# First attention of a two-layer network: loop written out, four buffers for copied probabilities, transposes ahead of products, output copies on VectorE

### What is the reference?

```python
num_remain = max(min(Sq, MIN_REMAIN), Sq - int(Sq * MASK_OUT))   # 128
_, draft_indices = jax.lax.top_k(draft, num_remain)
mask = jnp.full((B, H, Sq, Sq), neg, dtype)
mask = mask.at[b_idx, h_idx, s_idx, draft_indices].set(0.0)
mask = jnp.where(causal_future[None, None, :, :], neg, mask)
scores = jnp.einsum('bhqd,bhkd->bhqk', qr, kr) / np.sqrt(HD).astype(np.float32) + mask
attn = jax.nn.softmax(scores, axis=-1)
out = jnp.einsum('bhqk,bhkd->bhqd', attn, v)
```

### What does the change do?

- The loop over turns is replaced by all 96 steps written out on each engine; indices that were computed in registers become constants. SyncE's loop over pairs of groups is written out too.
- `pT` has four buffers in place of two. The semaphores `pT_out` and `attended` are one each and count chunks through the kernel. The two banks of `ps_t` stay.
- TensorE's step transposes chunk 2 ahead of the product of chunk 0, and chunk 3 ahead of the product of chunk 1.
- The copy of `ps_o` to `o_all` leaves ScalarE. VectorE makes it, one step later, between `below` and `finish`.

```diff
+    PT = 4
-        pT = m.sbuf("pT", [P, 2, R0 * P])
+        pT = m.sbuf("pT", [P, PT, R0 * P])
-        pT_out = m.sems("pT_out")
-        attended = m.sems("attended")
+        pT_out = m.sem("pT_out")
+        attended = m.sem("attended")
...
-            for u in range(-AHEAD, 0):
-                run(0, u, False)
-            with eng.Fori(0, TURNS - 1) as ii:
-                for u in range(UNITS):
-                    run(ii, u, False)
-            for u in range(UNITS):
-                run(TURNS - 1, u, True)
+        def turns(step, behind=0):
+            def at(n):
+                return (n // UNITS, n % UNITS) if 0 <= n < TURNS * UNITS else None
+            for n in range(-AHEAD, TURNS * UNITS + behind):
+                def has(stage, ahead):
+                    unit = at(n + ahead)
                     if unit:
                         stage(*unit)
+                step(has, lambda ahead: at(n + ahead), n % UNITS)
...
TensorE:
-                    pe.wait_ge(pT_out[bank], after(c))
+                    if n >= 2:
+                        pe.wait_ge(pT_out, n - 1)
...
-                    pe.wait_ge(pT_out[bank], after(c + 1))
+                    pe.wait_ge(pT_out, n + 1)
...
-                    last.then_inc(attended[bank], 1)
+                    last.then_inc(attended, 1)
...
                 has(turn(0), 0)
                 has(turn(1), 0)
                 has(scores, 9)
+                has(turn(2), 0)
                 has(attend(0), 0)
-                has(turn(2), 0)
+                has(turn(3), 0)
                 has(attend(1), 0)
-                has(turn(3), 0)
                 has(attend(2), 0)
                 has(attend(3), 0)
VectorE:
+            def output(ii, u):
+                chunks, i = CHUNKS[u % KINDS], ii * IN_TURN + u // KINDS
+                n, _, _ = chunk(ii, u, len(chunks) - 1)
+                dve.wait_ge(attended, n + 1)
+                first, last = chunks[0][0], chunks[-1][0]
+                nc.vector.tensor_copy(o_all[:, i, first:last + 1, :].rearrange("p t n -> p (t n)"),
+                                     ps_o[:, 0:(last - first + 1) * R0 * HD0]).then_inc(scaled, 1)
             def step(has, at, u):
                 has(below, 2)
+                has(output, -1)
                 has(finish, 1)
ScalarE:
-                    act.wait_ge(attended[bank], after(c))
-                    nc.scalar.activation(pT[:, bank, :], ps_t[:, bank, :], ACT.Copy).then_inc(pT_out[bank], 1)
+                    if n >= PT:
+                        act.wait_ge(attended, n - PT + 1)
+                    nc.scalar.activation(pT[:, n % PT, :], ps_t[:, bank, :], ACT.Copy).then_inc(pT_out, 1)
-            def output(ii, u):
...
-                nc.scalar.activation(o_all[:, i, first:last + 1, :].rearrange("p t n -> p (t n)"),
-                                     ps_o[:, 0:(last - first + 1) * R0 * HD0], ACT.Copy).then_inc(scaled, 1)
-                has(output, 0)
```

More of the change, by code:

```diff
@@ L641, in chunk @@
         def chunk(ii, u, x):
[L643 to L655, removed]
+            n = ii * IN_TURN * PER_GROUP + u // KINDS * PER_GROUP + sum(len(CHUNKS[k]) for k in range(u % KINDS)) + x
+            return n, n % 2, n // 2
+        def turns(step, behind=0):
+            def at(n):
+                return (n // UNITS, n % UNITS) if 0 <= n < TURNS * UNITS else None
+            for n in range(-AHEAD, TURNS * UNITS + behind):
                 def has(stage, ahead):
-                    unit = at(ahead)
+                    unit = at(n + ahead)
                     if unit:
                         stage(*unit)
-                step(has, at, u)
-            for u in range(-AHEAD, 0):
-                run(0, u, False)
-            with eng.Fori(0, TURNS - 1) as ii:
-                for u in range(UNITS):
-                    run(ii, u, False)
-            for u in range(UNITS):
-                run(TURNS - 1, u, True)
+                step(has, lambda ahead: at(n + ahead), n % UNITS)
         @block.sync
         def _(sp):
[L673 to L677, removed]
+            for i in range(2, GROUPS):
+                sp.wait_ge(scored, 2 * KINDS * (i - 1))
+                load_heads(sp, q_dram, k_dram, qT, kT, i, i % 2, heads_in[i % 2])
         @block.tensor
         def _(pe):
-            start_ahead(pe, heads_in, *attended)
+            start_ahead(pe, heads_in)
             pe.wait_ge(consts_ready, 6 + SLOTS)
@@ L708, in stage @@
                     qt, kb = CHUNKS[u % KINDS][x]
-                    bank, c = chunk(ii, u, x)
+                    n, bank, c = chunk(ii, u, x)
                     rows = exps[u] if qt == 0 else probs[u % KEPT]
@@ L729, in stage @@
                     col = (qt - chunks[0][0]) * R0 * HD0
-                    bank, c = chunk(ii, u, x)
+                    n, _, _ = chunk(ii, u, x)
                     if x == 0:
                         pe.wait_ge(scaled, after(ii * UNITS + u))
-                    pe.wait_ge(pT_out[bank], after(c + 1))
+                    pe.wait_ge(pT_out, n + 1)
                     for j in range(R0):
-                        last = nc.tensor.matmul(ps_o[:, col + j * HD0:col + (j + 1) * HD0], pT[:, bank, j * P:(j + 1) * P],
+                        last = nc.tensor.matmul(ps_o[:, col + j * HD0:col + (j + 1) * HD0], pT[:, n % PT, j * P:(j + 1) * P],
                                                 v_all[:, i, kb, :], start=(x == 0 and j == 0),
                                                 stop=(kb == qt), skip_group_check=True)
-                    last.then_inc(attended[bank], 1)
+                    last.then_inc(attended, 1)
                 return stage
@@ L750, in step @@
                 has(scores, 9)
+                has(turn(2), 0)
                 has(attend(0), 0)
-                has(turn(2), 0)
+                has(turn(3), 0)
                 has(attend(1), 0)
-                has(turn(3), 0)
                 has(attend(2), 0)
                 has(attend(3), 0)
-            turns(pe, step)
+            turns(step)
         @block.vector
@@ L860, in step @@
                 has(statistics, 9)
+            start_ahead(dve, scaled)
             dve.wait_ge(consts_ready, 6 + SLOTS)
-            turns(dve, step)
+            turns(step, behind=1)
         @block.gpsimd
@@ L948, in step @@
                 move(1, moved_far, at, u % 2)
-            turns(pool, step)
+            turns(step)
         @block.scalar
         def _(act):
-            start_ahead(act, exped, pT_out, scaled)
+            start_ahead(act, exped)
             def exponentials(ii, u):
@@ L992, in stage @@
                         return
-                    bank, c = chunk(ii, u, x)
+                    n, bank, c = chunk(ii, u, x)
                     act.wait_ge(turned[bank], c + 1)
-                    act.wait_ge(attended[bank], after(c))
-                    nc.scalar.activation(pT[:, bank, :], ps_t[:, bank, :], ACT.Copy).then_inc(pT_out[bank], 1)
-                return stage
-            def output(ii, u):
[L1000 to L1003, removed]
-                nc.scalar.activation(o_all[:, i, first:last + 1, :].rearrange("p t n -> p (t n)"),
-                                     ps_o[:, 0:(last - first + 1) * R0 * HD0], ACT.Copy).then_inc(scaled, 1)
+                    if n >= PT:
+                        act.wait_ge(attended, n - PT + 1)
+                    nc.scalar.activation(pT[:, n % PT, :], ps_t[:, bank, :], ACT.Copy).then_inc(pT_out, 1)
+                return stage
             def step(has, at, u):
@@ L1016, in step @@
                 has(count_above(0), 7)
-                has(output, 0)
-            turns(act, step)
+            turns(step)
 class Norm:
```

### Where does the old version spend its time?

How to read it: one execution, slowest core, us unless ns; L and a number is a source line. 1 busy time by engine, 2 the same in 40 slices (tenths; PEclk the granted TensorE clock), 3 DMA queues, 4 the chain that set the end, 5 groups by cost and what they waited for, 6 DMA issues and landing times. The chain is left out here.

```text
span 3561.5 us, 49097 instructions
## 1 busy us (share of the span) xinstructions
PE 3033.4 (85%) x13997; PEld 2359.9 (66%) x13997; DVE 2034.5 (57%) x4778; ACT 1801.9 (51%) x4816; POOL 1189.6 (33%) x3421
## 2 busy tenths in 40 slices
PE   7277777777777767778999998999999999999989
PEld 6166666666666656754444445888888888888864
DVE  7498888888888889876111112443433433433435
ACT  3799999999999979811100002232332332232221
POOL 3677777777777757501000000100100110010000
PEclk9555555555555555557999999999999999999989
DMA  5100000000000000012000000000000000000001
GB/s 172 55 26 21 19 19 19 19 18 19 19 19 19 19 18 10 1 68 79 9 0 0 0 0 36 18 30 0 29 12 18 12 18 29 12 18 12 1 16 48
DMA packets 41417, 85.05 MB, mean 24 GB/s; under 512 B 11508, under 2 KB 11768, under 8 KB 38640
## 3 DMA queue, kind: packets, MB, share of 16 engines
q1 hardware_dynamic: 41204, 83.05, 7.2%
HBM read 68.32 MB, written 14.68 MB: 23 GB/s over the span
## 5 line engine op out<-in xcount | busy, mean ns | idle before, releaser
L983 ACT ACTIVATE a_junk_act<-a_exps,a_thr 128x256 bf16<-128x256 f32 (+2 forms) x1536 | 922.8, 612 | 1.1 <-POOL a_thr L930 1.1
L735 PEld LDWEIGHTS a_ps_o<-v_all,a_pT 128*128 128x128 f32 x2560 | 573.3, 333 | 14.4 <-ACT x_all L1004 7.6
L735 PE MATMUL a_ps_o<-v_all,a_pT 128*128 (+1 forms) x2560 | 561.4, 366 | 11.4 <-ACT a_pT L996 11.4
L1601 POOL TENSOR_TENSOR a_probs<-a_probs,a_rinv 128x1024 f32<-128x1024 f32 x64 | 121.4, 1898 | 1117.8 <-DVE a_rinv L1627 1117.8
L694 PE MATMUL a_ps_s<-a_kT,a_qT 64*128 64x384 f32 (+3 forms) x512 | 146.0, 616 | 385.1 <-ACT a_exps L965 363.6
L694 PEld LDWEIGHTS a_ps_s<-a_kT,a_qT 64*128 64x128 f32 x512 | 69.2, 296 | 443.4 <-ACT a_exps L965 404.3
L1424 PE MATMUL a_ps_p<-a_xT_high,a_w_low 128*128 128x512 f32 (+1 forms) x768 | 316.9, 413 | 6.9 <-DVE a_w_low L1612 6.9
L1540 ACT ACTIVATE a_probs<-a_probs 128x1024 f32<-128x1024 f32 x64 | 67.8, 1060 | 497.6 <-DVE a_probs L1620 497.6
L983 ACT ACTIVATION_READ_ACCUMULATOR a_junk_act<-a_exps,a_thr 128x1 f32 x1536 | 306.1, 199 | 0.0
L1653 DVE TENSOR_TENSOR x_all<-a_ps_y,x_all 128x512 f32<-128x512 f32 (+1 forms) x128 | 88.5, 692 | 380.0 <-PE a_ps_y L1506 380.0
L1427 PE MATMUL a_ps_p<-a_xT_high,a_w_high 128*128 128x512 f32 (+1 forms) x768 | 301.3, 392 | 0.0
(11 more groups left out here) (219 smaller groups left out, 6121.3 us busy)
## 6 DMA issues: line engine op xcount, KB each, us to landing
a_qT<-q_scratch SPq DMA_DIRECT2D x256, 64.0 KB, 1.9
a_loaded<-in_w1T SPq DMA_DIRECT2D x8, 1536.0 KB, 6.3
a_kT<-k_scratch SPq DMA_DIRECT2D x256, 32.0 KB, 1.7
a_loaded<-in_wo1T SPq DMA_DIRECT2D x8, 1024.0 KB, 4.8
xT_all<-in_qw_gu SPq DMA_DIRECT2D x4, 1376.0 KB, 5.7
p_xT<-in_xT SPq DMA_DIRECT2D x16, 256.0 KB, 6.3
q_scratch<-p_high SPq DMA_DIRECT2D x16, 256.0 KB
q_scratch<-p_low SPq DMA_DIRECT2D x16, 256.0 KB
```

The costliest lines, as they stand in the source:

```text
L735: last = nc.tensor.matmul(ps_o[:, col + j * HD0:col + (j + 1) * HD0], pT[:, bank, j * P:(j + 1) * P], v_all[:, i, kb, :], start=(x == 0 an ...
L983: last = nc.scalar.activation(junk_act[:, c, j, 0:L], exps[u][:, j, col:col + L], ACT.Sign, bias=thr[:, u, j:j + 1], scale=-1.0, accum_out ...
```

### How fast was the old version?

| | before |
|---|---|
| median of 3 runs | 3564.83 us (3561.39 to 3565.06) |
| the profiled execution's own time | 3563.31 us |
| its span | 3561.5 us |
| PE / DVE / ACT / POOL busy, share of the span | 85% / 57% / 51% / 33% |
| first attention, steps 0 to 95 | from about 200 to 1546 us |

### Faster or slower?

Run time went down by 1.8%.

The changed kernel takes 3499.47 us (median of 4 runs, 3499.32 to 3500.03), against 3563.36 us before in the same comparison: a ratio of 0.9821, 95% interval 0.9809 to 0.9834, or 63.9 us less.

A forecast was written before the change was run, and what follows sets the result against it. VectorE, needing 1151 us in the looped turns, was taken as the limit: 1211 becomes about 1166 us, a gain of 45. With 12 from the last turn, 57 us come off 3564.8, giving 3508 us, range 3482 to 3545.

The forecast's parts named there:

- Most of the 51.2 us of waits go, about 43.: Looped turns of the first attention: ScalarE's 51.2 us of waits for transposed probabilities mostly go, about 43 us.
- VectorE needs 1151 us before it has waited for anything: Looped turns: VectorE's 1058.5 us busy, 74.3 us before counting missing ones and up to 18.5 us of copies make 1151 us.
- 1211 becomes 1166: Looped turns: limited by VectorE, whose 60.9 us slack can't all be had, they fall to about 1166 us, gaining 45.
- the allowance behind its floor: Looped turns: the time expected beyond VectorE's 1151 us, since not all slack can be had, giving about 1166 us.
- The output copy leaves ScalarE and gives about 10 us.: Looped turns: moving the output copy frees ScalarE of 18.5 us recorded busy, taken as 10 because records overlap.
- the copy's place would cost no wait: TensorE's place for the copy costs nothing, as VectorE's flag already waits for products of the same step.
- Without the loop the issue gaps go.: Looped turns: writing out the loop removes a few microseconds of issue gaps, counted in what ScalarE alone would allow.
- The last turn gives 12.: Last turn: of ScalarE's waits, 20.7 us for transposes and 12.5 us for products before the output, 12 us are gained.
- The way to the other side: Written-out VectorE code skips the re-selection at 84 further places; at 1.5 us each about 3645 us; chance of slower 0.05.

### Why was the prediction right?

The forecast was 3508 us (3482 to 3545), faster with a chance of 0.90. Measured were 3499.47 us, 63.9 us less than before, where 57 had been forecast.

**The main cause.** Before, ScalarE was nearly full in the looped turns (busy for 1135.1 of 1211 us) and stood still for 51.2 us waiting until TensorE had transposed a unit's later chunks, because the transposes stood behind products. Putting the transposes ahead of the products, with four buffers so that the copies needn't wait for the products either, took these waits to zero. Done alone, with loops and ScalarE's output copy kept, it brought the kernel from 3563.31 to 3507.51 us: 55.8 of the 63.9 us. With the old order put back into the changed kernel it took 3548.96 us, with two buffers put back 3539.93 us. From 200 to 1350 us the first shows ScalarE waiting 50.8 us for transposes, the second 43.6 us for products. Either half alone, with the written-out code and the output copy on VectorE, gives only a small part: four buffers without the order 6.1 us, the order without the buffers 15.1 us, of 55.6 us.

**"Most of the 51.2 us of waits go, about 43."** The mechanism was right, and all of them went. The trace before pointed to it: from 200 to 1280 us ScalarE waited 49 times for a transpose, 1.1 us at the longest, and the product that stood ahead of the third chunk's transpose took 1.84 us in one step, so moving it behind is more than enough.

**"VectorE needs 1151 us before it has waited for anything; that caps the gain, and not all of its 60.9 us behind the scores can be had: 1211 becomes 1166."** VectorE was the right limit, and the allowance behind its floor was the term that was mis-sized. The turns took 1154 us, 3 above the floor rather than 15, and VectorE's wait for scores went from 60.9 us to nothing. That the floor itself came within 3 us is in part luck, as two errors in it cancel. It left out VectorE's other idle time, mostly short gaps and the waits inside the re-selection: 17.3 us before (1211 less 1058.5, 74.3 and 60.9), 17.5 us after. And it added 18.5 us of busy time for the copies, while VectorE's busy time rose by 5.3 us only (1058.5 to 1063.7): the copies are recorded with 19.6 us but take about 13 us from start to start, and where the rest of the difference went no run shows. I had taken the wait as an independent loss of which a share would stay. It was one and the same delay: ScalarE reached its exponentials late, TensorE's scores followed these, and VectorE followed the scores. With ScalarE's waits gone and the output copy still on ScalarE, 7.6 us of VectorE's waits were left (200 to 1350 us); with the copy on VectorE none; with the old order put back 37.8 us.

**"The output copy leaves ScalarE and gives about 10 us."** As time of ScalarE this holds: next start less start is 0.10 us for a 128x64 copy and 0.16 us for a 128x128 one, so 64 and 32 of them make 11.5 us, about 10 of them in the looped turns. As a gain of the kernel it is nothing. With the copy put back on ScalarE the kernel took 3497.67 us, ratio to before 0.9811 (0.9795 to 0.9828), against 0.9821 (0.9809 to 0.9834) with it on VectorE. The same copies take 0.13 and 0.20 us of VectorE, about 15 us in all, and a second set of them on VectorE made the kernel 14.7 us slower, so VectorE had no slack to give. That the copy's place would cost no wait held in the looped turns, where VectorE never waits for a product, but not in the last one, where it waits 15.1 us. The Trainium skill says in "Perfetto Trace Analysis", section "Optimizing Scalar/DVE Operations", that VectorE's fixed cost for an access to PSUM is larger than ScalarE's (about 125 against 51 ns); the trace agrees in direction, with 0.03 to 0.04 us more per copy on VectorE, which is about half of the difference between those two figures.

**"Without the loop the issue gaps go."** They did on ScalarE (5.0 us before) and on GpSimd (16.5 us before), six of each, one for every turn end in the stretch. Writing out alone gave 3555.06 us, 8.3 us less. The forecast gave it only these few microseconds of ScalarE, and by VectorE's limit they added nothing to the sum. On top of buffers and order, with the output copy on ScalarE in both, it took the kernel from 3507.51 to 3497.67 us; of VectorE's "issue" gaps before counting the missing ones 22.1 us are still there (26.5 before), so most of them never belonged to the loop.

**"The last turn gives 12."** It gave about 7 (135 to 128 us; by the marks in both traces, the last output copy starts 63.3 us earlier and the turn itself 56.8 us earlier, 6.5). ScalarE's two waits there, 33.2 us before, became 30.3 us, all of it for transposes: the wait ahead of the output went with the copy, and the other rose from 20.7 us. VectorE now waits 15.1 us for the last products. With the output copy back on ScalarE the two waits were 11.1 and 17.4 us, 28.5 in all, and the last turn gave 8.0 us (65.4 less 57.4). With buffers and order alone, loops kept, they were 10.9 and 12.7 us, 23.6 in all, and it gave 9.9 us (53.2 less 43.3). The gain of the last turn follows the fall of these two waits in order, not in size; why they fall less in the written-out kernels no run shows.

**The way to the other side, a dearer skip over the re-selection in written-out code,** did not come. Its price of 1.5 us for each skip stood in no row. VectorE's idle time at this place went from 74.3 to 72.8 us, with the same longest gap of 3.2 us.

The two errors of size, 12 us too little in the turns and 5 too much in the last turn, make up the 7 us between forecast and result. Set beside the parts, the forecast of 45 and 12 us is close to what buffers and order alone gave, 43.3 and 9.9 us. What it missed is what the written-out code adds to them in the turns, 14.1 us with the output copy on ScalarE (57.4 less 43.3). So that the sum came near is owed to a right main term, and not to a right price for every part.

### What carries over to other kernels?

When two steps of a pipeline share buffers, look for the wait that remains if only one of order and depth is changed: here ScalarE's idle time changed its releaser from transposes to products when buffers were missing, and most of the gain came only with both (55.8 us for the pair). A wait of a second engine that follows from the first engine's delay is no separate loss; it goes with its cause, so take the gain down to the busiest engine's own floor. Before moving a small operation between two engines that are both near full, work out both floors: the copy moved 11.5 us off one and about 15 us onto the other, and the kernel's time stayed.

### What did the runs show of the hardware that was not expected?

ScalarE's recorded durations grew when it never stood still, though its instructions started at the same distances. The Sign count of 128x256 elements starts 0.49 us after the one before in both kernels shown here. Here are two of them in the timeline of the kernel before, with the read of the accumulator between:

```profile
605.78 0.51 ACT L983 ACTIVATE a_junk_act<-a_exps,a_thr 128x256 bf16<-128x256 f32 x1
606.18 0.21 ACT L983 ACTIVATION_READ_ACCUMULATOR a_junk_act<-a_exps,a_thr 128x1 f32 x1
606.27 0.52 ACT L983 ACTIVATE a_junk_act<-a_exps,a_thr 128x256 bf16<-128x256 f32 x1
```

And here the same in the changed kernel with the output copy back on ScalarE:

```profile
604.77 1.16 ACT L970 ACTIVATE a_junk_act<-a_exps,a_thr 128x256 bf16<-128x256 f32 x1
605.17 0.85 ACT L970 ACTIVATION_READ_ACCUMULATOR a_junk_act<-a_exps,a_thr 128x1 f32 x1
605.26 1.16 ACT L970 ACTIVATE a_junk_act<-a_exps,a_thr 128x256 bf16<-128x256 f32 x1
```

In this kernel the read of the accumulator grew step by step while ScalarE ran without a pause, and fell back after the one long wait, at the re-selection. Its rows for 205 to 225, 245 to 265, 500 to 520 and 1232 to 1252 us (least/median/greatest ns):

```profile
L970 ACT ACTIVATION_READ_ACCUMULATOR a_junk_act<-a_exps,a_thr x26: 320/326/356, 205.0 to 224.4; 128x1 f32 x26
...
L970 ACT ACTIVATION_READ_ACCUMULATOR a_junk_act<-a_exps,a_thr x26: 413/422/459, 245.1 to 264.5; 128x1 f32 x26
...
L970 ACT ACTIVATION_READ_ACCUMULATOR a_junk_act<-a_exps,a_thr x22: 822/825/924, 499.8 to 519.8; 128x1 f32 x22
...
L970 ACT ACTIVATION_READ_ACCUMULATOR a_junk_act<-a_exps,a_thr x21: 207/221/264, 1232.5 to 1251.6; 128x1 f32 x21
```

The later end is real for those who wait. GpSimd starts its correction 0.25 us after the recorded end in the kernel before (611.89 and 612.14 us) and 0.26 us after it here (608.90 and 609.16). This distance is 0.24 to 0.26 us in all 131 of GpSimd's waits of over 0.5 us for these counts in the kernel before, and in 98 of 99 here (200 to 1340 us). The Trainium skill says in "Perfetto Trace Analysis", section "Per-instruction lifecycle: what the profiler-reported window actually captures", that for ScalarE and VectorE the recorded end is the acknowledgement of the write and that the next instruction may begin earlier. The overlapping records agree; why the end falls behind as it does, no run here shows.

It is of use for reading: the whole-run mean of this read is 199 ns in the kernel before, 282 ns in the changed one and 695 ns with the output copy on ScalarE. With the old order put back into the changed kernel, where ScalarE waits again, it is 199 ns (200 to 1350 us). The reads were longest where ScalarE alone set the pace, but they are no exact measure of how full it is. From 200 to 1350 us they average 380 ns with buffers and order alone, where ScalarE is idle for 34.1 us, and 288 ns in the changed kernel, where it is idle for 29.9 us.
